# A graph convolution's scores: column sums in four stripes, brought to item order by VectorE's block transposition

## The diff under test

The column sums are made in four stripes of 32 columns of each of the six chunks of items. They lie in a bank at partitions 0, 32, 64 and 96, 192 values on each, and VectorE transposes them in blocks of 32 by 32, after which each item's sum is on that item's partition. Chunks have 125 items, so stripes begin at every 31st item and overlap by one; the rows of `RT` and of `Z` are placed to match, 128 of them, with zero rows of `RT` where an item would stand twice. `spread` is a loaded table of places that brings `di` back to the items' order. The last pair's `duEW` goes from GpSimd to VectorE, the eight steps of `Q` are taken four ahead of the column sums and four behind `Z`, the order of TensorE's list changes, and each tile of R is loaded by a DMA of its own.

```diff
-    WIDE = ITEMS // 3
+    STRIPES, STEP = P // ONE, IC // 4
-    LOADS = [(0, 1), (1, 1), (2, 1), (3, 1), (4, 2), (6, 2), (8, 2)] + [(t, 1) for t in range(10, TILES)]
+    LOADS = [(t, 1) for t in range(TILES)]
...
             for n in range(4, len(LOADS)):
                 load(n)
+            sp.dma_start(spread[:, :], item_places).then_inc(s_spread, 16)
...
+            act.wait_ge(s_X, 1)
+            act.wait_ge(s_fw, 1)
+            nc.scalar.activation(XN[:, :], PB[B_X][:, 0:HALF], ACT.Identity, bias=FW[:, H:H + 1]).then_inc(s_XN, 1)
...
             pool.wait_ge(s_cdeg, 1)
-            nc.gpsimd.tensor_tensor(di[:, :], cdeg[:, :], half_neg[0:IC, 0:CH], ALU.pow).then_inc(s_di, 1)
-            scaled(PAIRS - 1)
+            nc.gpsimd.tensor_tensor(di[:, :], cdeg[:, :], half_neg[:, 0:CH], ALU.pow).then_inc(s_di, 1)
...
-            nc.vector.tensor_scalar(XT[:, :], PB[B_X][:, 0:HALF], FW[:, H:H + 1], None, ALU.add).then_inc(s_X, 1)
+            items = PB[B_X][:, 0:HALF]
+            nc.vector.tensor_scalar(XT[:, :].rearrange("p (c a r) -> p c a r", a=STRIPES, r=ONE),
+                                    bass.AP(items.tensor, items.offset,
+                                            [list(items.ap[0]), [IC, CH // 2], [STEP, STRIPES], [1, ONE]]),
+                                    FW[:, H:H + 1], None, ALU.add).then_inc(s_X, 1)
...
-            for t in range(8):
-                nc.vector.scalar_tensor_tensor(out=Q[:, t, :], in0=gb_row, scalar=sdeg[:, t:t + 1],
-                                               in1=duEW[:, t, :], op0=ALU.mult, op1=ALU.add).then_inc(s_Q, 1)
+            def own(tiles):
+                for t in tiles:
+                    nc.vector.scalar_tensor_tensor(out=Q[:, t, :], in0=gb_row, scalar=sdeg[:, t:t + 1],
+                                                   in1=duEW[:, t, :], op0=ALU.mult, op1=ALU.add).then_inc(s_Q, 1)
+
+            own(range(0, 4))
             dve.wait_ge(s_cs_mm, 1)
-            nc.vector.tensor_scalar(csum[:, :], PB[B_CS][0:3 * ONE, 0:WIDE], 1.0, FLOOR,
-                                    ALU.add, ALU.max).then_inc(s_csum, 1)
-            dve.wait_ge(s_ct, 1)
-            nc.vector.tensor_copy(cdeg[:, :].rearrange("p (a k) -> p a k", k=2),
-                                  PB[B_CT][0:IC, 0:2 * P].rearrange("p (k a r) -> p a k r", k=2, r=ONE)[:, 0:3, :, 0]
-                                  ).then_inc(s_cdeg, 1)
+            nc.vector.transpose(csum[:, :, :].rearrange("p k q -> p (k q)"),
+                                PB[B_CS][:, 0:CH * ONE]).then_inc(s_csum, 1)
+            dve.wait_ge(s_csum, 1)
+            nc.vector.tensor_scalar(cdeg[:, :], csum[:, :, 0], 1.0, FLOOR, ALU.add, ALU.max).then_inc(s_cdeg, 1)
+            last = slice(TILES - 2, TILES)
+            dve.wait_ge(s_du, PAIRS)
+            nc.vector.tensor_tensor(duEW[:, last, :], EW[:, PAIRS - 1, :, :], du[:, last].unsqueeze(2)
+                                    .to_broadcast([P, 2, H]), ALU.mult).then_inc(s_duEW_last, 1)
...
+            own(range(4, 8))
             dve.wait_ge(s_DI, 1)
-            dve.wait_ge(s_X, 1)
-            nc.vector.tensor_tensor(V1[:, :], PB[B_DI][:, 0:HALF], XT[:, :], ALU.mult).then_inc(s_V1, 1)
+            dve.wait_ge(s_XN, 1)
+            nc.vector.tensor_tensor(V1[:, :], PB[B_DI][:, 0:HALF], XN[:, :], ALU.mult).then_inc(s_V1, 1)
...
             def column_sums(source, first=False, final=False):
-                for a in range(3):
-                    last = nc.tensor.matmul(PB[B_CS][ONE * a:ONE * a + ONE, 0:WIDE], ones[:, :],
-                                            source[:, WIDE * a:WIDE * a + WIDE], start=first, stop=final)
+                chunks = source.rearrange("p (k i) -> p k i", k=CH)
+                for a in range(STRIPES):
+                    last = nc.tensor.matmul(PB[B_CS][ONE * a:ONE * a + ONE, 0:CH * ONE], ones[:, :],
+                                            chunks[:, :, STEP * a:STEP * a + ONE], start=first, stop=final)
...
-            def column_sums_by_item():
-                pe.wait_ge(s_csum, 1)
-                for k in range(2):
-                    last = nc.tensor.transpose(PB[B_CT][0:IC, P * k:P * k + 3 * ONE], csum[:, IC * k:IC * k + IC],
-                                               ident[0:3 * ONE, 0:3 * ONE])
-                last.then_inc(s_ct, 1)
...
                 for j in pairs:
-                    if j >= 4:
+                    if j >= 2:
                         users_own(j)
...
-            for j in range(2, 5):
+            for j in range(2, 6):
                 column_sums_of_part(j - 2)
                 aggregate(j)
-            column_sums_of_part(3)
-            aggregate(5, (0,))
             column_sums_of_tile(TILES - 2)
             column_sums_of_part(4)
             column_sums_of_tile(TILES - 1)
-            aggregate(5, (1,))
-            column_sums_by_item()
             aggregate(6)
-            for j in range(4):
+            for j in range(2):
                 users_own(j)
+            aggregate(PAIRS - 1)
             item_scales()
-            aggregate(PAIRS - 1)
             pe.wait_ge(s_Z, 1)
```

More of the change, by code:

```diff
@@ L13, in lightgcn_scores @@
     small: bass.AP,
+    item_places: bass.AP,
     scores: bass.AP,
@@ L75, in lightgcn_scores @@
         EW = sb("EW", [P, PAIRS, 2, H])
-        XT = sb("XT", [P, HALF])
+        XT = sb("XT", [P, CH // 2 * P])
+        XN = sb("XN", [P, HALF])
         half_neg = sb("half_neg", [P, TILES])
@@ L84, in lightgcn_scores @@
         Q = sb("Q", [P, TILES, H])
[L85 to L88, removed]
+        spread = sb("spread", [P, IC])
+        csum = sb("csum", [P, CH, ONE])
+        cdeg = sb("cdeg", [P, CH])
+        di = sb("di", [P, CH])
+        Z = sb("Z", [P, CH, H])
         V1 = sb("V1", [P, HALF])
@@ L96, in lightgcn_scores @@
         PB = [ctx.enter_context(nc.psum_tensor(f"PB{i}", [P, 512], f32)) for i in range(8)]
-        B_U, B_G, B_X, B_CS, B_DI, B_CT, B_XT = (0, 1), 2, 3, 4, 5, 6, 7
+        B_U, B_G, B_X, B_CS, B_DI, B_XT = (0, 1), 2, 3, 4, 5, 7
         SLOTS = [(4, 5), (6, 7), (2, 3)]
@@ L107, in lightgcn_scores @@
         s_sdeg, s_bS, s_Q, s_QP = (sem(f"s_{n}") for n in ("sdeg", "bS", "Q", "QP"))
-        s_part, s_cs_mm, s_csum, s_ct, s_cdeg = (sem(f"s_{n}") for n in ("part", "cs_mm", "csum", "ct", "cdeg"))
+        s_part, s_cs_mm, s_csum, s_cdeg = (sem(f"s_{n}") for n in ("part", "cs_mm", "csum", "cdeg"))
+        s_spread, s_duEW_last, s_XN = sem("s_spread"), sem("s_duEW_last"), sem("s_XN")
         s_di, s_DI, s_Z = sem("s_di"), sem("s_DI"), sem("s_Z")
@@ L265, in _ @@
             pool.wait_ge(s_sdeg, 2)
-            pool.wait_ge(s_duEW, PAIRS)
+            pool.wait_ge(s_duEW, PAIRS - 1)
+            pool.wait_ge(s_duEW_last, 1)
             biased(slice(8, 16))
@@ L307, in _ @@
             nc.vector.tensor_tensor(Z[:, :, :].rearrange("p (b c) h -> p c b h", b=2),
-                                    PB[B_XT][0:IC, 0:CH * H].rearrange("p (c b h) -> p c b h", b=2, h=H),
+                                    PB[B_XT][:, 0:CH * H].rearrange("p (c b h) -> p c b h", b=2, h=H),
                                     di[:, :].rearrange("p (b c) -> p c b", b=2).unsqueeze(3)
-                                    .to_broadcast([IC, CH // 2, 2, H]), ALU.mult).then_inc(s_Z, 1)
+                                    .to_broadcast([P, CH // 2, 2, H]), ALU.mult).then_inc(s_Z, 1)
+            own(range(4, 8))
             dve.wait_ge(s_DI, 1)
-            dve.wait_ge(s_X, 1)
-            nc.vector.tensor_tensor(V1[:, :], PB[B_DI][:, 0:HALF], XT[:, :], ALU.mult).then_inc(s_V1, 1)
+            dve.wait_ge(s_XN, 1)
+            nc.vector.tensor_tensor(V1[:, :], PB[B_DI][:, 0:HALF], XN[:, :], ALU.mult).then_inc(s_V1, 1)
             dve.wait_ge(s_V1, 1)
@@ L354, in feature_weights, with aggregate @@
                 last.then_inc(s_fw_mm, 1)
-            def aggregate(j, halves=(0, 1)):
-                pe.wait_ge(s_duEW, j + 1)
-                for t in (2 * j + s for s in halves):
+            def aggregate(j):
+                pe.wait_ge(s_duEW, min(j + 1, PAIRS - 1))
+                if j == PAIRS - 1:
+                    pe.wait_ge(s_duEW_last, 1)
+                for t in (2 * j, 2 * j + 1):
                     pe.wait_ge(s_R[load_of(t)], 16)
@@ L399, in features_by_item @@
                 for c in range(CH // 2):
-                    last = nc.tensor.transpose(PB[B_XT][0:IC, c * P:(c + 1) * P], XT[:, c * IC:(c + 1) * IC], ident)
+                    last = nc.tensor.transpose(PB[B_XT][:, c * P:(c + 1) * P], XT[:, c * P:(c + 1) * P], ident)
                 last.then_inc(s_XT, 1)
@@ L404, in item_scales @@
                 pe.wait_ge(s_di, 1)
+                pe.wait_ge(s_spread, 16)
                 for c in range(CH // 2):
@@ L408, in item_scales @@
                         last = nc.tensor.matmul(PB[B_DI][H * b:H * b + H, c * IC:(c + 1) * IC],
-                                                di[:, k:k + 1].to_broadcast([IC, H]), ident[0:IC, 0:IC],
```

(13 more changed lines are left out.)

## The program it belongs to

```python
d_u = jnp.clip(1.0 + R.sum(axis=1), 1e-08) ** (-0.5)
d_i = jnp.clip(1.0 + R.sum(axis=0), 1e-08) ** (-0.5)
item_feats = item_feature_matrix @ feat_w + feat_b
fu = d_u[:, None] * user_emb
fi = d_i[:, None] * item_feats
support_u = d_u[:, None] * (fu + R @ fi)
support_i = d_i[:, None] * (fi + R.T @ fu)
user_out = support_u @ gcn_w + gcn_b
item_out = support_i @ gcn_w + gcn_b
return user_out @ item_out.T
```

## Where the time went without the edit

| | |
|---|---|
| time, median of 2 runs | 59.05 us (58.71 to 59.39) |
| the profiled execution's own time | 59.02 us |
| its span | 56.9 us |
| TensorE (PE) busy | 49.6 us, 87% |
| ScalarE (ACT) busy | 26.6 us, 47% |
| VectorE (DVE) busy | 25.5 us, 45% |
| GpSimd (POOL) busy | 15.0 us, 26% |
| DMA | 19.78 MB, mean 347 GB/s |
| granted TensorE clock | 0.991 |

### Its profile

The page is one execution under the profiler, slowest core; times in us unless marked ns, Lnnn a source line. Parts: engine busy times, 40 slices in busy tenths (PEclk is TensorE's granted clock), DMA queues, the critical chain, the costliest instruction groups (busy, mean ns, idle before and its releaser), DMA issues.

```text
span 56.9 us, 1060 instructions
## 1 busy us (share of the span) xinstructions
PE 49.6 (87%) x397; PEld 26.3 (46%) x397; DVE 25.5 (45%) x43; ACT 26.6 (47%) x56; POOL 15.0 (26%) x34
## 2 busy tenths in 40 slices
PE   3999689999499999999999999999999999995000
PEld 1348175233134233344779556546645774961000
DVE  0000405029998899622548070195009608329000
ACT  4406329338999993600005360495039618349000
POOL 2000053540867788179880000000000000000000
PEclk9999999999999999999999999999999999999996
DMA  0799999999999999999999999936990699598990
GB/s 0 175 378 318 354 370 428 430 417 413 407 405 407 396 430 410 436 414 419 423 432 427 426 414 419 406 139 282 409 401 0 252 405 409 219 378 313 376 355 2
DMA packets 5476, 19.78 MB, mean 347 GB/s; under 512 B 608, under 2 KB 1504, under 8 KB 5472
## 3 DMA queue, kind: packets, MB, share of 16 engines
q1 hardware_dynamic: 5328, 19.53, 86.7%
q10 hardware_dynamic: 144, 0.19, 0.9%
HBM read 13.57 MB, written 6.14 MB: 346 GB/s over the span
## 4 chain that ended last, share of the span: by engine, by line
PE 62%; DMA 13%; SPq 7%; DVE 3%; ACT 3%; POOL 2%; issue 1%; POOLq 0%
PE PB L436 19%; PE PB L453 17%; PE PB L361 15%; DMA R<-ratings 13%; PE PB L369 5%; DVE Y L330 3%; ACT Y L175 3%; SPq L129 3%; PE PB L420 3%; PE PB L408 1%; SPq L138 1%; POOL du L229 1%; SPq L135 1%; SPq L134 1%; POOL duEW L235 1%
## 5 line engine op out<-in xcount | busy, mean ns | idle before, releaser
L175 ACT ACTIVATE Y<-R 128x750 f32<-128x750 f32 x16 | 13.1, 821 | 8.0 <-DMA R<-ratings 7.9
L330 DVE TENSOR_SCALAR Y<-PB,du 128x375 f32<-128x375 f32 x16 | 9.7, 609 | 11.9 <-PE PB L453 11.6
L361 PE MATMUL PB<-R,duEW 128*64 128x375 f32 x64 | 12.0, 489 | 0.4 <-POOL duEW L235 0.4
L436 PE MATMUL PB<-RT,Z 125*64 125x128 f32 (+1 forms) x144 | 11.5, 311 | 0.0
L188 ACT ACTIVATE Y<-PB,du 128x375 f32<-128x375 f32 x16 | 9.2, 573 | 3.2 <-PE PB L453 2.5
L436 PEld LDWEIGHTS PB<-RT,Z 125*64 125x64 f32 x144 | 8.6, 137 | 2.7 <-issue 1.0
L287 DVE TENSOR_REDUCE Y<-R 128x750 f32<-128x1500 f32 x5 | 8.4, 1711 | 0.4 <-DMA R<-ratings 0.4
L182 ACT COPY U<-PB 128x128 f32<-128x128 f32 (+1 forms) x6 | 1.8, 301 | 14.1 <-PE PB L436 14.1
L453 PE MATMUL PB<-Vo,U 64*128 64x375 f32 x32 | 6.8, 502 | 0.0
L361 PEld LDWEIGHTS PB<-R,duEW 128*64 128x64 f32 x64 | 3.8, 136 | 5.8 <-issue 3.2
L453 PE MATMUL PB<-Vs,U 64*128 64x375 f32 x32 | 6.5, 482 | 0.0
(11 more groups left out here) (41 smaller groups left out, 26.2 us busy)
## 6 DMA issues: line engine op xcount, KB each, us to landing
RT<-ratings_T SPq DMA_DIRECT2D x8, 768.0 KB, 17.3
scores<-Y SPq DMA_DIRECT2D x6, 750.0 KB, 4.1
R<-ratings SPq DMA_DIRECT2D x10, 375.0 KB, 10.5
R<-ratings SPq DMA_DIRECT2D x3, 750.0 KB, 8.8
scores<-Y SPq DMA_DIRECT2D x5, 187.5 KB, 3.6
FT<-item_feat_T SPq DMA_DIRECT2D x1, 375.0 KB, 6.5
scores<-Y SPq DMA_DIRECT2D x1, 375.0 KB, 2.4
WET<-weights_emb_T SPq DMA_DIRECT2D x1, 320.0 KB, 3.0
```

The source lines that it names most:

```text
L175: nc.scalar.activation(Y[:, t % 8 * ITEMS:(t % 8 + 1) * ITEMS], R[:, t, :], ACT.Identity, accum_out=rsum[:, t:t + 1]).then_inc(s_rsum, 1)
L330: nc.vector.tensor_scalar(scores_out(j, x, 1), PB[SLOTS[n % 3][1]][:, 0:HALF], du[:, 2 * j + 1:2 * j + 2], None, ALU.mult).then_inc(s_Y[1], 1)
L361: last = nc.tensor.matmul(PB[B_G][H * b:H * b + H, 0:HALF], duEW[:, t, :], R[:, t, b * HALF:(b + 1) * HALF], start=(t == 0), stop=(t == TI ...
L436: last = nc.tensor.matmul(bank[H * s:H * s + H, at:at + k * P], Z[:, c, :], RT[0:IC, first:first + k, c, s, :], start=False, stop=(c == CH ...
```

## Forecast, written ahead of the run

TensorE, almost never idle from 15.7 us to the last scores, bounds the kernel. Gains of 0.5 (start), 0.5 (column sums) and 0.39 us (transpositions), less 0.2, sum to 1.2; waits leave near 1.0: 58.0 us, range 57.3 to 58.9.

## Timing with the edit

Change in run time: +1.1%.

The changed kernel takes 59.62 us (median of 43 runs, 58.99 to 60.54), the kernel before 59.30 us beside it (42 runs, 58.27 to 60.49). The ratio is 1.0112, 95% interval 1.0084 to 1.014: the changed kernel is 0.5 to 1.1% slower, and the forecast was 58.0 us. The profiled execution took 59.72 us with a span of 57.8 us (before: 59.02 and 56.9), so the two traces lie 0.7 us apart where the medians lie 0.3.

The account below looks back on a forecast made before the run.

Parts of the forecast that it names:

- The step that failed: On VectorE, four steps of Q now stand between Z and the V chain; the first score may wait 0.2 us for Vo.
- The start of TensorE's full stretch: With tile 4 loaded singly, TensorE's stretch without idle time from 15.7 us was to start only 0.5 us earlier.
- The column sums: On TensorE, overlapping shorter stripes (192 columns for 250) should give about 0.09 us on each of six sums, 0.5 us.
- the rival in which it doesn't: Fourth stripe doesn't overlap: six sums 0.2 us more each, V chain late, 59.4 us; no own chance, slower overall 0.04.
- Tile 15: Its row sum starts at 22.97 us on its load and was said not to move.
- The two transpositions of Q behind the first scores: On TensorE, two of Q's four transpositions move behind the first scores and lose overlap, about 0.2 us back.
- their two transpositions: On TensorE, the two transpositions that go with the change, a gain of 0.39 us.

## Afterwards

### Why the prediction was wrong

Forecast: 58.0 us, about 1.0 us faster. Measured: 59.62 us against 59.30, slower (ratio 1.0112, 1.0084 to 1.014), and above the range.

**The step that failed.** The prediction saw that four steps of Q (the users' own terms) now stand between Z and the V chain on VectorE, and put that at 0.2 us of waiting for the first score. It gave no price for the steps themselves and did not name GpSimd there. Where the steps stood before, eight took 1.8 us, so four about 0.9 us. In their new place four took 2.52 us, because GpSimd ran its two large operations in the same stretch (1.04 us from 27.13, 1.33 us from 28.25). Two of the four were caught, one by each, and ended only when that operation did. So V1 started at 29.77 us instead of 27.85, and TensorE stood 1.50 us before the first score, which came at 32.26 us instead of 31.62. This is the main cause. With GpSimd's two operations held back and nothing else changed, the four steps took 0.86 us, TensorE did not stand before the first score, which came 1.63 us earlier (30.63 for 32.26), and the kernel took 57.90 us, a ratio of 0.985 (0.9726 to 0.998) to the kernel before. So the steps' place was not the fault; what they cost beside GpSimd was left out. With the four steps moved behind Vs the kernel took 57.65 us, a ratio of 0.9825 (0.9711 to 0.9938): a gain of the forecast's size. The move of the steps and their transpositions, put alone into the kernel before, made that slower (ratio 1.0213).

What to see: the steps that were held read SBUF for both tensors (Q from the bias row and the scaled embeddings). V1, which reads one tensor from PSUM, ran beside the same GpSimd operation at 0.55 us. The Trainium skill, "SBUF — State Buffer", section "Who interferes with whom", says the same: VectorE and GpSimd share one pair of ports under an exclusive lock, and a VectorE instruction with two SBUF inputs contends with a GpSimd instruction that reads SBUF. The traces agree: a step that takes 278 ns at the median took 1287, until GpSimd's operation was over. The ports themselves were not put to a test of their own. The two Vs operations, copies of one SBUF tensor with a number per partition added, were slowed too when GpSimd met them (1.48 us for 0.85). Both halves were there to see before: GpSimd's two operations at 27.3 to 29.7 us in the profile, and steps with two SBUF inputs put there by the diff; they had not been laid over each other.

**The start of TensorE's full stretch**: forecast 0.5 us earlier, and counted in the sum in full. The start came, the aggregation of tile 4 at 14.99 us instead of 15.71, but it was worth next to nothing. TensorE did not stand between 15.71 us and the first scores in the kernel before; in the changed kernel it stood for the load of tile 14 and for VectorE's sum of the late tiles 12 and 13, 0.65 us together:

```profile
22.54 0.54 PE L393 MATMUL PB<-R,ones 128*32 128x192 f32 x8 [0.30 <-DMA R<-ratings]
23.43 0.54 PE L393 MATMUL PB<-Y,ones 128*32 128x192 f32 x8 [0.35 <-DVE Y L302]
```

With tiles 4 to 9 loaded in pairs again and nothing else undone, that start was back at 15.69 us, and still the first propagation came no later (27.80 us for 27.97) and the kernel took 59.55 us.

**The column sums**: forecast 0.09 us less for each. Right: the matmuls of one sum span 0.54 us instead of 0.62, and sums in a row follow each other after 0.36 us instead of 0.42. The fourth stripe overlaps with the others, eight matmuls in less time than six took; the rival in which it doesn't did not happen.

**The transposition on VectorE**: from the last column sum to the items' degrees took some 0.7 us instead of 1.4, and gave nothing. GpSimd was busy with the last tiles' inverse roots until 25.5 us and started the items' roots only then, 0.2 us later than before.

**Tile 15**: said not to move. It moved: its row sum started at 23.48 us instead of 22.97. Loading pairs again left the late tiles where they were, so the single loads are not the reason. What this cost was not measured by itself; Z came 0.2 us later.

**The two transpositions of Q behind the first scores**: forecast 0.2 us back. They took 0.36 us there (33.73 to the next propagation at 34.09).

With the four steps moved behind Vs, out of GpSimd's way, the size of the forecast comes out: the first score 1.19 us earlier than before (30.43 for 31.62), 0.36 us of it given back by the transpositions, the span 0.9 us shorter. That it fits so well is in part luck. In that trace the aggregation of tile 4 starts at 15.65 us, only 0.06 us earlier than before, so the 0.5 us for the start are not in the gain. The gain is the shorter list: from there to the first propagation TensorE takes 12.06 us instead of 13.19, 1.13 us less, where the forecast had 0.9 us for the column sums and their two transpositions; the two transpositions of Q that moved behind the scores are in the difference too.

### What to carry to other kernels

Before moving an operation of VectorE, lay it over GpSimd's timeline in its new place: one that reads two SBUF tensors can be held until GpSimd's operation is over, here 1287 ns for 278. An idle-looking slot on an engine is worth what the operation costs in that slot, not what it cost where it stood. Work that is needed late, like these four steps (wanted only at the propagations behind the first scores), belongs behind the chain that the first scores wait for: moved there, they took 0.87 us and the span went from 57.8 to 56.0 us. And an earlier start of a stretch is worth only what no later wait takes back, here 0.72 us of start against 0.65 us of standing.

### What the runs showed of the hardware

Which tile lands late goes with a DMA packet that fetches instructions; that the packet is the cause was not tested. In the kernel before, one such packet lies between 20.0 and 20.5 us, and tile 15 is the one that lands late (its row sum starts at 22.97 us, after 1.13 us of waiting); in the changed kernel, it lies between 18.0 and 18.5 us, and tile 12 is late. The row of the DMA queue in that half microsecond of the changed kernel (packets, MB, share of 16 engines):

```profile
q8 instruction: 1, 0.02, 13.7%
```

13.7% of 16 engines over 0.5 us would be 1.1 us of one of them (an estimate from this row). ScalarE's row of tile 12 in the changed kernel:

```profile
20.60 0.83 ACT L182 ACTIVATE Y<-R 128x750 f32<-128x750 f32 x1 [1.47 <-DMA R<-ratings]
```

The row sums of the singly loaded tiles start about 0.95 us apart up to there; that of tile 12 came 2.4 us behind that of tile 11, and all later ones kept the delay. The packet came at 18.5 to 19.0 us in the kernel with the steps behind Vs, where tile 13 was late, and at 19.0 to 19.5 in the kernel before with the steps moved, where tile 14 was. In all of these traces the late tile's row sum starts 2 to 3 us after the packet. How the packet would hold a tile up stays open. The Trainium skill, "Runtime: NRT & Kernel Launch", section "Instruction fetch mechanics", says that instructions are fetched in blocks of 16 KiB through a DMA queue while the engine runs; the packet of 0.02 MB agrees with the size.
